# Second MLP layers of a vision tower as three split products instead of float32 ones

## What was changed

The three second layers become split products. VectorE rounds `hT` to `hT_high`, GpSimd subtracts to get `hT_low`, and the weights are split once into pairs (high, low). Each chunk then takes high x high, high x low and low x high. In the mlp and last stages a tile of 128 tokens stays stationary: its high part streams 384 columns (both halves of the pair), its low part 192, and the two halves of the result, side by side in PSUM, are added on VectorE in one step more. In the patch stage the weights are stationary and 512 tokens stream, so the result comes by feature: five products of 128x512 for each chunk, no copy and no transposes; the last 64 features come as two halves on different partitions, which ScalarE moves and VectorE adds. `hT` shrinks to a ring of 3 chunks, whose slots come free when GpSimd has subtracted. In the mlp stage the normalisation of a group moves from the end of its turn to between the roundings of the next turn; in the last stage it is placed between the roundings of the same turn. The raw weights of the two first MLPs are staged in buffers that are used later, and VectorE splits the second one too at the start of the patch stage (`split_pair`, and a copy into `ff2_rest`). Cut to its core:

```diff
+HRING = 3
...
+def split_pair(dve, raw, pair, steps, n=0):
+
+    dve.tensor_copy(pair[:, :, 0, :], raw).then_inc(steps, 1)
+    dve.wait_ge(steps, n + 1)
+    return dve.tensor_tensor(pair[:, :, 1, :], raw, pair[:, :, 0, :].bitcast(F32), ALU.subtract)
...
```

Patch stage, TensorE:

```diff
-                                wait(pe, gelued, KM * (i - 1) + k - 1)
+                            wait(pe, gelued, KM * (i - 1) + k - 1)
                             packed_layer(pe, ps_h[k % 2][:, :], w["ff1_high"], w["ff1_low"], xT, span(k, P)).then_inc(hidden, 1)
-                        for t in range(TILES):
-
-                            wait(pe, y_copied, TILES * (i - 1) + t - 1)
-                            for k in range(KM):
-                                if t == 0:
-                                    wait(pe, gelued, KM * (i - 1) + k + 1)
-                                last = pe.matmul(ps_y[t % 2][:, 0:DIM], hT[:, k, span(t, P)], w["ff2"][:, k, :],
-                                                 start=(k == 0), stop=(k == KM - 1))
-                            last.then_inc(y_summed, 1)
-                        for t in range(TILES):
-                            wait(pe, y_copied, TILES * (i - 1) + t + 1)
+
+                        pe.wait_ge(ff2_split, 3)
+                        wait(pe, y_ready, 2 * (i - 1))
+                        pair = w["ff2_pair"]
+
+                        def low_products(k):
+                            wait(pe, h_low, KM * (i - 1) + k + 1)
                             for c in range(2):
-
-                                last = pe.transpose(ps_h[c][:, span(t, P)], y[:, t, feature_cols(c)], w["ident"][:, :])
-                        last.then_inc(y_turned, 1)
+                                cols = pair[:, k, 0, 0:P] if c == 0 else ff2_rest[:, k, :, :].rearrange("p a n -> p (a n)")
+                                last = pe.matmul(ps_y[c][:, :], cols, hT_low[:, k, :], start=False, stop=(k == KM - 1))
+                            return last
+
+                        for k in range(KM):
+                            pe.wait_ge(h_high, KM * (i - 1) + k + 1)
+                            for a in range(2):
+                                pe.matmul(ps_y[0][:, :], pair[:, k, a, 0:P], hT_high[:, k, :], start=(k == 0 and a == 0), stop=False)
+                            pe.matmul(ps_y[1][:, :], ff2_rest[:, k, :, :].rearrange("p a n -> p (a n)"), hT_high[:, k, :], start=(k == 0), stop=False)
+                            if k > 0:
+                                low_products(k - 1)
+                        low_products(KM - 1).then_inc(y_mm, 1)
...
```

Patch stage, ScalarE:

```diff
+                            wait(act, h_low, KM * (i - 1) + k + 1 - HRING)
+                            act.activation(hT[:, k % HRING, :], ps_h[k % 2][:, :], ACT.Gelu_apprx_tanh,
                                            bias=w["ff1_b"][:, k:k + 1]).then_inc(gelued, 1)
-                        for t in range(TILES):
-                            wait(act, y_summed, TILES * (i - 1) + t + 1)
-
-                            wait(act, y_turned, i - 1)
-                            act.activation(y[:, t, :], ps_y[t % 2][:, 0:DIM], ACT.Copy).then_inc(y_copied, 1)
-                        for c in range(2):
-                            wait(act, y_turned, i)
-
-                            wait(act, y_stored, 32 * (i - 1))
-                            rows, at = (slice(0, P), 0) if c == 0 else (slice(REST, P), 2)
-                            act.activation(yT[rows, at, :], ps_h[c][rows, :], ACT.Identity,
-                                           bias=w["ff2_col"][rows, c:c + 1]).then_inc(y_high, 1)
+                        act.wait_ge(y_mm, i)
+                        wait(act, y_stored, 32 * (i - 1))
+                        act.activation(y_rest[REST:P, :], ps_y[1][0:REST, :], ACT.Identity,
+                                       bias=w["ff2_col"][0:REST, 1:2]).then_inc(rest_moved, 1)
+                        act.activation(yT[:, 0, :], ps_y[0][:, :], ACT.Identity, bias=w["ff2_col"][:, 0:1]).then_inc(y_high, 1)
+                        act.wait_ge(rest_summed, i)
+                        act.activation(yT[REST:P, 2, :], y_rest[REST:P, :], ACT.Copy).then_inc(y_high, 1)
...
```

Patch stage, GpSimd:

```diff
+                    if active(1):
+                        for k in range(KM):
+                            pool.wait_ge(h_high, KM * (i - 1) + k + 1)
+                            pool.tensor_tensor(hT_low[:, k, :], hT[:, k % HRING, :], hT_high[:, k, :].bitcast(F32),
+                                               ALU.subtract).then_inc(h_low, 1)
...
```

Patch stage, VectorE:

```diff
+                    if active(1):
+                        wait(dve, y_mm, i - 1)
+                        for k in range(KM):
+                            wait(dve, gelued, KM * (i - 1) + k + 1)
+                            dve.tensor_copy(hT_high[:, k, :], hT[:, k % HRING, :]).then_inc(h_high, 1)
...
+                        dve.wait_ge(rest_moved, i)
+                        dve.tensor_tensor(y_rest[REST:P, :], ps_y[1][REST:P, :], y_rest[REST:P, :], ALU.add).then_inc(rest_summed, 1)
+                        dve.wait_ge(y_high, 2 * (i - 1) + 1)
+                        dve.scalar_tensor_tensor(yT[:, 1, :], ps_y[0][:, :], w["ff2_col"][:, 0:1], yT[:, 0, :].bitcast(F32),
+                                                 ALU.add, ALU.subtract).then_inc(y_ready, 1)
+                        dve.wait_ge(y_high, 2 * i)
+                        dve.wait_ge(rest_summed, i)
+                        dve.tensor_tensor(yT[0:REST, 2, :], y_rest[REST:P, :], yT[REST:P, 2, :].bitcast(F32),
+                                          ALU.subtract).then_inc(y_ready, 1)
...
```

MLP stage, TensorE:

```diff
-                        wait(pe, gelued, KM * i)
                         for t in range(TILES):
 
                             wait(pe, added, TILES * (i - 1) + t - 1)
-                            layer(pe, ps_f[t % 2][:, 0:DIM], [hT[:, k, span(t, P)] for k in range(KM)],
-                                  [w["ff2"][:, k, :] for k in range(KM)]).then_inc(summed, 1)
+                            for k in range(KM):
+                                if t == 0:
+                                    pe.wait_ge(h_high, KM * (i - 1) + k + 1)
+                                pe.matmul(ps_f[t % 2][:, 0:2 * DIM], hT_high[:, k, span(t, P)],
+                                          w["ff2_pair"][:, k, :, :].rearrange("p a n -> p (a n)"), start=(k == 0), stop=False)
+                                if k > 0:
+                                    if t == 0:
+                                        wait(pe, h_low, KM * (i - 1) + k)
+                                    pe.matmul(ps_f[t % 2][:, 0:DIM], hT_low[:, k - 1, span(t, P)], w["ff2_pair"][:, k - 1, 0, :],
+                                              start=False, stop=False)
+                            if t == 0:
+                                wait(pe, h_low, KM * i)
+                            pe.matmul(ps_f[t % 2][:, 0:DIM], hT_low[:, KM - 1, span(t, P)], w["ff2_pair"][:, KM - 1, 0, :],
+                                      start=False, stop=True).then_inc(summed, 1)
...
```

MLP stage, ScalarE and GpSimd:

```diff
-                            wait(act, summed, TILES * (i - 1))
-                            act.activation(hT[:, k, :], ps_h[k % 2][:, :], ACT.Gelu_apprx_tanh,
+                            wait(act, h_low, KM * (i - 1) + k + 1 - HRING)
+                            act.activation(hT[:, k % HRING, :], ps_h[k % 2][:, :], ACT.Gelu_apprx_tanh,
                                            bias=w["ff1_b"][:, k:k + 1]).then_inc(gelued, 1)
...
                         wait(pool, added, TILES * (i - 1))
                         pool.tensor_tensor(x2b[:, :, :], x2[:, :, :],
                                            w["ff2_b"][:, :].unsqueeze(1).to_broadcast([P, TILES, DIM]), ALU.add).then_inc(biased, 1)
+                        for k in range(KM):
+                            pool.wait_ge(h_high, KM * (i - 1) + k + 1)
+                            pool.tensor_tensor(hT_low[:, k, :], hT[:, k % HRING, :], hT_high[:, k, :].bitcast(F32),
+                                               ALU.subtract).then_inc(h_low, 1)
                         wait(pool, varied, i)
                         pool.tensor_tensor(rstd[:, :], vare[:, :], power[:, :], ALU.pow).then_inc(rooted, 1)
...
```

MLP stage, VectorE:

```diff
+                    if active(2):
+                        wait(dve, rooted, i - 1)
+                        wait(dve, u_turned, 2 * (i - 2))
+                    for k in range(KM):
+                        if active(1):
+                            wait(dve, gelued, KM * (i - 1) + k + 1)
+                            if k == 0:
+                                wait(dve, summed, TILES * (i - 1))
+                            dve.tensor_copy(hT_high[:, k, :], hT[:, k % HRING, :]).then_inc(h_high, 1)
+                        if active(2) and k < TILES:
+                            last = dve.tensor_scalar(un[:, k, :], h[:, k, :], mv[:, k, 0:1], rstd[:, k:k + 1],
+                                                     ALU.subtract, ALU.mult)
```

(135 more changed lines are left out.)

53 lines of the change are left out of this document (31 added, 22 removed).

## The computation

```python
def ff(y):                                             # used twice
    return gelu_tanh(y @ ff1_w + ff1_b) @ ff2_w + ff2_b
x = layernorm(patches(image) @ patch_w + patch_b, ln_g, ln_b) + pe
identity = x
x = window_attention(ff(x)) + identity                 # patch stage: ff(x)
x = ff(x) + x                                          # mlp stage
x = cosine_attention(x)
# router: two bits of each token
h = x + bits[:, :, 0:1] * attention(layernorm(x))
f = gelu_exact(layernorm(h) @ fc1_w.T + fc1_b) @ fc2_w.T + fc2_b     # last stage
out = h + bits[:, :, 1:2] * f
out = out + selected_low_rank(out, lra_down, lra_up)
```

## Where the time went without the edit

| what | value |
|---|---|
| time, median of 3 runs | 1228.86 us (1228.83 to 1230.66) |
| profiled execution, its own time | 1229.33 us |
| span in the profile | 1227.5 us |
| TensorE matmul busy | 1128.2 us (92%) |
| TensorE weight load busy | 933.6 us (76%) |
| VectorE busy | 702.7 us (57%) |
| ScalarE busy | 587.7 us (48%) |
| GpSimd busy | 407.0 us (33%) |
| granted TensorE clock, mean | 0.94 of full |

### One profiled run, no edit

The page is one execution under the profiler, slowest core; times in us unless marked ns, Lnnn a source line. Parts: engine busy times, 40 slices in busy tenths (PEclk is TensorE's granted clock), DMA queues, the critical chain, the costliest instruction groups (busy, mean ns, idle before and its releaser), DMA issues. The chain is left out here.

```text
span 1227.5 us, 27895 instructions
## 1 busy us (share of the span) xinstructions
PE 1128.2 (92%) x10028; PEld 933.6 (76%) x10028; DVE 702.7 (57%) x1682; ACT 587.7 (48%) x1121; POOL 407.0 (33%) x581
## 2 busy tenths in 40 slices
PE   6999999699997999977999997789699997999997
PEld 6999998678885899954555555565588886989987
DVE  3332342068885464444999986656288883454542
ACT  0333323168874444433666665545378873233231
POOL 2122111147775111122544542211177772011010
PEclk8999999689999999987999999778699998999999
DMA  9723312113331111111111112554223322132231
GB/s 255 221 91 114 129 64 77 39 42 90 106 91 54 39 46 45 38 39 26 37 29 38 34 24 60 162 160 133 77 75 99 106 61 72 41 93 65 52 80 40
DMA packets 107894, 96.55 MB, mean 79 GB/s; under 512 B 21014, under 2 KB 101465, under 8 KB 106778
## 3 DMA queue, kind: packets, MB, share of 16 engines
q1 hardware_dynamic: 101402, 89.02, 25.2%
q10 hardware_dynamic: 6400, 6.29, 1.5%
HBM read 54.26 MB, written 34.73 MB: 73 GB/s over the span
## 5 line engine op out<-in xcount | busy, mean ns | idle before, releaser
L1193 POOL TENSOR_TENSOR cos_probs<-cos_probs,cos_rtotal 128x384 f32<-128x384 f32 x64 | 53.2, 832 | 80.2 <-DVE cos_rtotal L1233 79.5
L212 PE MATMUL patch_ps_patch<-front_patch_w,patch_raw 128*128 128x192 f32 x384 | 67.4, 334 | 9.9 <-DMA patch_raw<-in_patches 9.6
L212 PEld LDWEIGHTS patch_ps_patch<-front_patch_w,patch_raw 128*128 128x128 f32 x384 | 64.1, 195 | 10.9 <-DMA patch_raw<-in_patches 7.0
L212 PE MATMUL last_ps_f<-weights_fc,last_hT 128*128 128x192 f32 x384 | 67.0, 328 | 0.8 <-ACT last_hT L1878 0.8
L1379 ACT ACTIVATE mlp_hT<-mlp_ps_h,weights_ff_b 128x512 f32<-128x512 f32 x48 | 33.1, 689 | 67.9 <-PE mlp_ps_h L245 67.9
L212 PEld LDWEIGHTS last_ps_f<-weights_fc,last_hT 128*128 128x128 f32 x384 | 62.2, 190 | 2.6 <-ACT last_hT L1878 1.7
L212 PE MATMUL mlp_ps_f<-weights_ff,mlp_hT 128*128 128x192 f32 x384 | 63.9, 327 | 0.0
L429 PE MATMUL patch_ps_y<-weights_ff,patch_hT 128*128 128x192 f32 x384 | 63.7, 326 | 0.0
L543 DVE SCALAR_TENSOR_TENSOR patch_yT<-patch_ps_h,front_ff_col,patch_yT 128x512 fp32r<-128x512 f32 x8 | 6.0, 751 | 100.5 <-ACT patch_yT L465 100.5
L429 PEld LDWEIGHTS patch_ps_y<-weights_ff,patch_hT 128*128 128x128 f32 x384 | 62.8, 190 | 0.7
L212 PEld LDWEIGHTS mlp_ps_f<-weights_ff,mlp_hT 128*128 128x128 f32 x384 | 62.2, 190 | 0.3 <-ACT mlp_hT L1379 0.2
(11 more groups left out here) (275 smaller groups left out, 3113.1 us busy)
## 6 DMA issues: line engine op xcount, KB each, us to landing
patch_raw<-in_patches SPq DMA_DIRECT2D x8, 1536.0 KB, 7.4
scratch_y<-patch_yT ACTq DMA_DIRECT2D x16, 384.0 KB, 3.1
weights_part_xs<-scratch_y SPq DMA_DIRECT2D x16, 384.0 KB, 3.6
scratch_zn<-router_znT SPq DMA_DIRECT2D x16, 384.0 KB, 3.3
weights_part_xs<-scratch_zn SPq DMA_DIRECT2D x16, 384.0 KB, 3.5
ffn_res<-scratch_zb SPq DMA_DIRECT2D x16, 200.0 KB, 2.9
scratch_x<-patch_x SPq DMA_DIRECT2D x8, 384.0 KB, 3.0
tok_res<-scratch_x SPq DMA_DIRECT2D x16, 192.0 KB, 2.8
```

Of the source, the lines that this page charges most:

```text
L212: last = pe.matmul(out, a, b, start=(n == 0), stop=(n == len(lhs) - 1))
L1193: pool.tensor_tensor(probs[:, ring, :, :], probs[:, ring, :, :], rtotal[:, ring % 2, :].unsqueeze(2).to_broadcast([P, HH, SEQ]), ALU.mult) ...
```

## On the chip

The edit cost 5.2% of the run time.

The changed kernel takes 1292.86 us (median of 4 runs, 1289.91 to 1293.75), the kernel before 1228.84 us (4 runs, 1225.59 to 1230.66): a ratio of 1.052, 95% interval 1.0491 to 1.0548. It is 64 us slower.

A forecast was written before the change was run, and what follows sets the result against it. TensorE was taken to bound all three stages. The terms summed to 1229 - 9 - 9 + 28 = 1239 us, taken as 1236 us because the waits might be overdrawn, range 1214 to 1251 us.

The forecast's parts named there:

- TensorE bounds the three stages: Patch, mlp and last stages: TensorE sets the time; in the mlp turn nothing else is between its lines.
- the patch stage gains 1.5 us in each of 8 turns: Patch stage: 30 wide products replace 24 float32 ones and 8 transposes go; 12 us less some 3 us.
- The narrower streams gain 9 us: Mlp and last stages: 24 pairs of 0.18 + 0.12 us, gaining 0.5 to 0.9 us a group, 9 us together.
- GpSimd's subtraction takes 1.3 us: Each group: six 128x512 subtractions on GpSimd, about 1.3 us each, 7.8 us together, more than the first layer takes.
- The ring of three chunks: Mlp stage: the ring of three holds back gelu and so the first layer; part of 2.3 us waiting a turn.
- 2.3 us of waiting a turn: Mlp and last stages: waiting because low parts come late, 16 x 2.3 = 37 us, taken as 28 us.
- the reduction from 37 to 28 us: Mlp and last stages: the 37 us of waiting, less what overlaps the cut stream, taken as 28 us.
- a rival in which GpSimd subtracts in 1.1 us and no wait appears: GpSimd keeps pace with the first layer and the kernel ends near 1211 us; chance of a faster kernel 0.32.

## Review

### Why the prediction was wrong

The forecast was 1236 us, range 1214 to 1251; measured 1292.86 us. The direction was right, the size was not. Read from the first starts of each stage's products, the patch part became 12.6 us shorter, the mlp stage went from 148.2 to 187.3 us and the last stage from 191.7 to 226.3 us.

- **TensorE bounds the three stages, and the patch stage gains 1.5 us in each of 8 turns, less 3 us for its start and end: 9 us.** TensorE did bound them in the kernel before (8.5 and 7.2 us idle in the mlp and last stages), and the gain came, with more: the patch stretch is 12.6 us shorter, because a turn went from 24.55 to 22.58 us, 2.0 us less. Some 3 us at the ends did appear (15.8 - 12.6 us). With the change in the patch stage alone the kernel took 1218.12 us, a ratio of 0.988.
- **The narrower streams gain 9 us in the mlp and last stages.** The sum had a slip: 24 pairs of 0.18 + 0.12 us are 7.2 us and not 7.0. The streams were a little better than either, 1.73 us for a tile in place of 1.92, so 6.9 us for a group. With the subtraction left out the two stages were only 5.2 us shorter than before together (+2.2 and -7.4 us), since the mlp stage still waited for its first rounding.
- **GpSimd's subtraction takes 1.3 us, longer than a chunk of the first layer.** Held: 1.34 us in the change, 1.25 us apart when nothing stands between them. The ring of three chunks held the first layer back, as forecast: TensorE waited 14.2 us of the mlp stage for its banks. (The 768 columns that the subtraction was sized from have a bias of 192 columns, repeated, as second operand, and not two full operands.)
- **The step that failed: "2.3 us of waiting a turn", 37 us in 16 turns, taken as 28 us.** It counted the subtractions as if VectorE's rounding ran beside them, and it counted no price of the waits beyond their length. The two stages lost 73.7 us against before; against the run without the subtraction, in which the new streams and additions are in place, it is 79 us, 4.9 us a turn.

The main cause of the measured loss is that VectorE's copy and normalisation (one source, SBUF to SBUF) and GpSimd's operations exclude each other. In the mlp stage of the changed kernel a rounding takes 1.49 us beside a subtraction and 0.43 us alone, so rounding and subtraction form one chain of 1.70 us per chunk, against 1.17 us at which the first layer delivers; with the first rounding's wait behind the biased residual, TensorE waited 1.61 us and 1.85 us in the turn that was read, and 3.6 us a turn on average. In the last stage the normalisations wait out the subtractions (1.0 us each on average, 0.37 us with GpSimd idle) and the roundings behind them are late. With the same GpSimd work but both VectorE operations in a form that does not exclude it (a rounding takes 0.69 us in the middle of a GpSimd operation), the kernel took 1243.04 us instead of 1292.86 (ratios to the kernel before 1.0095 and 1.052), and the two stages gave back 22.5 + 24.6 = 47.1 of the 79 us. (In that run the normalisation passes its values through; its size and place are kept.)

Of those 47.1 us about 19 are idle time of TensorE (36.3 to 26.8 us in the mlp stage, 28.9 to 19.4 in the last) and 28 are busy time (150.97 to 137.98 us, 197.38 to 182.32): the same products ran slower, and the mean granted clock of the two stages was 0.86 and 0.93 with the exclusion, 0.93 and 0.99 without. So the price of these waits was more than twice their length. That splitting is read from busy times whose ends are modelled. In a run with idle products in the mlp stage's waits, which held the clock at 0.98, 1.5 us were saved in the turn that was read, between the transposes of a group and the next power; the stage as a whole became 5.3 us shorter, as the idle products ran past the waits (1288.7 us, ratio 1.0456).

The other 31.8 us, between the run without exclusion and the one with no subtraction at all (mlp stage 164.8 to 150.4 us, last 201.7 to 184.3), are the subtraction's own length together with its late start. That is what I had forecast as 28 us, so this term alone was sized about right; the reduction from 37 to 28 us was a judgement that no run tests by itself. Here 24.3 us are idle time and only 7.5 us busy time, so a wait does not always cost more than twice its length: the last stage without exclusion still had 19.4 us of idle time at a granted clock of 0.99. Of the 14.4 us in the mlp stage the late start was 7.7 us: with the biased residual first and the rounding not waiting for the power, that stage took 157.1 us. How the 17.4 us of the last stage divide was not measured.

I named a rival in which GpSimd subtracts in 1.1 us and no wait appears; it did not occur. The one that I did not name stood in the trace of the kernel before. VectorE there, in an mlp turn, while GpSimd made the residual from 456.23 to 458.07 us:

```profile
456.38 2.67 DVE L1451 TENSOR_SCALAR mlp_un<-mlp_h,mlp_mv,mlp_rstd 128x192 f32<-128x192 f32 x4 [1.22 <-POOL mlp_rstd L1408]
```

Four normalisations of 192 columns took 2.67 us beside the residual; with GpSimd idle one takes 0.37 us. I took the residual's 1.84 us from this place to size a subtraction and did not ask what it did to the other engine.

### What to carry to other kernels

Before work is split over VectorE and GpSimd, price the pair, not each engine: here a copy, a rounding or a tensor_scalar from SBUF to SBUF on VectorE waited out the GpSimd operation that was running, so a chain that alternates between them cost the sum, 1.70 us per chunk. A slower form that leaves GpSimd alone can be the faster choice: with 0.69 us in place of 0.43 us for a rounding, and the normalisation's size and place in that form too, the kernel was 50 us faster. A kernel with the rounding alone in that form, which would compute the right result, was not run. And where TensorE was saturated, check the granted clock behind a new wait, since the products there may run at half clock: here TensorE's busy time grew by 28 us beside 19 us of waiting in one comparison, and by 7.5 us beside 24.3 us in another.

### What the runs showed of the hardware

- A maximum over an axis of length one rounds 128x512 from SBUF to SBUF in 0.69 us while GpSimd is in the middle of an operation; a copy of the same data takes 0.41 to 0.43 us with GpSimd idle and 1.49 to 1.79 us beside it. The Trainium skill, page "SBUF — State Buffer", section "Who interferes with whom", says that a tensor_reduce on trn2 never contends; the run agrees.
- Which engine loses goes by order. The copy that came 0.13 us after a subtraction lost 1.1 us. The other way round, GpSimd's power of 128x4 in the last stage of the changed kernel, which in most turns starts just after a rounding (1199.99 after 1199.94 us), took 1.24 us on average, against 1.01 us in the kernel before and in the run without exclusion. The subtractions took 1.34 us beside copies and 1.28 us in that run.
- In one mlp turn of the changed kernel TensorE waited 3.36 us until 441.79 us and again 1.27 us until 445.08 us, and the granted clock was 0.50 from 443 to 449 us; 0.50 is the lower of its two levels, 1.2 of 2.4 GHz. The 8 transposes in that stretch took 1.94 us in place of 1.03 to 1.04.
